# One block of a vision tower with mixture of experts on one core: loads, halves, the last groups and unread products reordered

## The edit

- **Loads.** The token groups are loaded two ahead: group g goes out when group g - 2 has landed. The attention weights come in three pieces, V (256 KB) behind group 3, Q and K (512 KB) behind group 4, the output weights (256 KB) behind group 5, each with its own semaphore.
- **Halves at a group's end.** The first half is now 334 tokens (three groups and one token), the second 258. K of the first half is made in the group loop, ahead of the last `value`; Q and K of the second half come behind the first `memory_den`.
- **Denominators.** They are made with the tokens on the partitions, so that epsilon, reciprocal and split work on tiles of 111 x 12 instead of 4 x 296; new `turn_den` transposes them back and ScalarE's `turn_copy` takes them out. One product instead of two then spreads them.
- **VectorE.** The bias `bo` is added to h earlier, ahead of the last `split_hnT`. The minimum and the feature of the second half stand between `invert_den(0)` and `row_max(0)`.
- **The last groups.** From t = 8 on VectorE does `residual` and `add_memory` of the last groups ahead of `rank`, `norm2` and `send`. GpSimd sends group t - 3 instead of t - 1.
- **Unread products.** `pass_time` is gone; `keep_busy` does seven products instead of five.

```diff
-HALF = T // 2
+HALF = GROUPS // 2 * G_ROWS + 1
...
-            sp.wait_ge(in_x[0], 16)
-            sp.dma_start(x_sb[:, 2, :, :], xT[2]).then_inc(in_x[2], 16)
-            sp.dma_start(w_sb[:, :, :, :], wqkvoT).then_inc(in_w, 16)
-            sp.wait_ge(in_x[1], 16)
-            for g in range(3, GROUPS):
+            for g in range(2, GROUPS):
+                sp.wait_ge(in_x[g - 2], 16)
                 sp.dma_start(x_sb[:, g, :, :], xT[g]).then_inc(in_x[g], 16)
+                if g == 3:
+                    sp.dma_start(w_sb[:, 2, :, :], wqkvoT[:, 2, :, :]).then_inc(in_w[0], 16)
+                if g == 4:
+                    sp.dma_start(w_sb[:, 0:2, :, :], wqkvoT[:, 0:2, :, :]).then_inc(in_w[1], 16)
+            sp.dma_start(w_sb[:, 3, :, :], wqkvoT[:, 3, :, :]).then_inc(in_w[2], 16)
...
+                if t == GROUPS + 2:
+
+                    pe.wait_ge(w_hi_done, 3)
+                    pe.wait_ge(w_lo_done, 3)
+                    for n in range(2):
+                        project_in(1, n)
...
                     value(t - 3)
-            pe.wait_ge(h_copied, GROUPS)
-            for n in range(2, len(WIDE)):
-                project_in(0, n)
-            pe.wait_ge(w_hi_done, 3)
-            pe.wait_ge(w_lo_done, 3)
-            for n in range(len(WIDE)):
-                project_in(1, n)
...
-                for m in range(2):
-                    mm = pe.matmul(bank[PT_BANK][0:HEADS, 0:HALF], z_sb[:, m, :], sqT[:, m, half(hf)], start=(m == 0), stop=(m == 1))
+                for g in HALF_GROUPS[hf]:
+                    for m in range(2):
+                        mm = pe.matmul(bank[PT_BANK][0:ROWS[g], g * HEADS:(g + 1) * HEADS], sqT[:, m, cols(g)], z_sb[:, m, :],
+                                       start=(m == 0), stop=(m == 1))
                 mm.then_inc(den_in_psum, 1)
...
+            def turn_den(hf):
+
...
+                pe.wait_ge(den_done, hf + 1)
+                for n, g in enumerate(HALF_GROUPS[hf]):
+                    R = ROWS[g]
+                    tr = pe.transpose(bank[(PV_BANK, PT_BANK)[hf]][0:2 * HEADS, n * G_ROWS:n * G_ROWS + R],
+                                      den_split[0:R, g, :, :].bitcast(F32).rearrange("p s h -> p (s h)"), ident[0:R, 0:R])
+                tr.then_inc(denT_in_psum, 1)
...
-                pe.matmul(bank[PV_BANK][:, 0:HALF], head_rows_r[:, m, :], denT_hi[:, half(hf)], start=True, stop=False)
-                pe.matmul(bank[PV_BANK][:, 0:HALF], head_rows_r[:, m, :], denT_lo[:, half(hf)], start=False, stop=True).then_inc(gate_in_psum, 1)
-                pe.matmul(bank[6 + n % 2][:, 0:HALF], mem_bd[:, m, :], sqT[:, m, half(hf)],
...
-            def pass_time(o, passes):
-
-                for n in range(passes):
-                    pe.matmul(o, wp_sb[:, 0, 0:P], wp_sb[:, 0, :][:, 0:o.shape[-1]], start=True, stop=True)
...
-                pass_time(bank[WO_BANK][:, D:2 * D], 1)
+                if g == 0:
+                    pe.wait_ge(in_w[2], 16)
...
-                    pass_time(bank[ROUTER_BANKS[g]][:, 2 * P + 2 * EXPERTS:512], 2)
...
             memory_den(0)
+            pe.wait_ge(h_copied, GROUPS)
+            for n in range(2, len(WIDE)):
+                project_in(0, n)
+            for n in range(2, len(WIDE)):
+                project_in(1, n)
+            turn_den(0)
             pe.wait_ge(mask_set, 1)
             score(0)
             memory_den(1)
             score(1)
             memory(0)
+            turn_den(1)
...
                     if t == 3 and stage == turn_probs:
                         memory(2)
+                    if t == 3 and stage == score:
                         memory(3)
...
-            keep_busy(5)
+            keep_busy(7)
...
                     split_w(t - 1)
+                if t == GROUPS:
+                    act.wait_ge(in_attn, 96)
+                    act.activation(gate[:, :], gate[:, :], ACT.Exp, scale=-1.0).then_inc(gate_exp, 1)
+                if t == GROUPS + 1:
+                    copy_q(0)
+                    copy_q(1)
                 if 2 <= t <= GROUPS + 1:
                     copy_hnT(t - 2)
+                if t == GROUPS + 2:
+                    exp_q(0)
+                    exp_q(1)
+                    copy_k(0)
+                    copy_k(1)
                 if t >= 3:
                     copy_v(t - 3)
 
 
...
+            def turn_copy(hf):
+                act.wait_ge(denT_in_psum, hf + 1)
+                act.activation(denT[:, DEN_HALF[hf]], bank[(PV_BANK, PT_BANK)[hf]][0:2 * HEADS, 0:DEN_HALF[hf].stop - DEN_HALF[hf].start], ACT.Copy).then_inc(denT_done, 1)
+
             copy_q(2)
...
-            read_den(1)
+            turn_copy(0)
...
             softmax(0)
             copy_gate(0)
+            turn_copy(1)
             copy_gate(1)
...
-                if t == 2:
-                    copy_gate(2)
-                    copy_gate(3)
+                    if t == 2 and stage == copy_probsT:
+                        copy_gate(2)
+                    if t == 3 and stage == softmax:
+                        copy_gate(3)
...
+            dve.wait_ge(in_attn, 96)
+            full = GROUPS - 1
+            dve.tensor_tensor(h[0:G_ROWS, 0:full, :], h[0:G_ROWS, 0:full, :], bo_b[:, :].unsqueeze(1).broadcast_to([G_ROWS, full, D]), ALU.add)
+            then(dve.tensor_tensor(h[0:ROWS[full], full, :], h[0:ROWS[full], full, :], bo_b[0:ROWS[full], :], ALU.add))
+            q_min(0)
+            q_min(1)
             split_hnT(GROUPS - 1)
+            feature(0)
+            feature(1)
...
-            for n, (m, hf) in enumerate(WIDE):
-                dve.wait_ge(q_done, n + 1)
-                dve.tensor_scalar(qneg[:, m, half(hf)], qT[:, m, half(hf)], 0.0, None, ALU.min).then_inc(qneg_done, 1)
-            for n, (m, hf) in enumerate(WIDE):
-                dve.wait_ge(qexp_done, n + 1)
-                dve.scalar_tensor_tensor(out=sqT[:, m, half(hf)], in0=qT[:, m, half(hf)], scalar=0.0,
-                                         in1=qneg[:, m, half(hf)], op0=ALU.max, op1=ALU.add).then_inc(sq_done, 1)
...
+                even = hi if ROWS[hi - 1] == G_ROWS else hi - 1
+                dve.wait_ge(den_in_psum, hf + 1)
+                ins = dve.tensor_scalar(den[:, lo:even, :], bank[PT_BANK][0:G_ROWS, lo * HEADS:even * HEADS].rearrange("p (g h) -> p g h", h=HEADS),
+                                        1e-6, None, ALU.add)
...
                 dve.wait_ge(den_read, hf + 1)
-                then(dve.reciprocal(denT[:, half(hf)], denT[:, half(hf)]))
-                then(dve.tensor_copy(denT_hi[:, half(hf)], denT[:, half(hf)]))
-                dve.tensor_tensor(denT_lo[:, half(hf)], denT[:, half(hf)], denT_hi[:, half(hf)].bitcast(F32), ALU.subtract).then_inc(den_done, 1)
+                then(dve.reciprocal(den[:, lo:hi, :], den[:, lo:hi, :]))
+                then(dve.tensor_copy(den_split[:, lo:hi, 0, :], den[:, lo:hi, :]))
+                dve.tensor_tensor(den_split[:, lo:hi, 1, :], den[:, lo:hi, :], den_split[:, lo:hi, 0, :].bitcast(F32), ALU.subtract).then_inc(den_done, 1)
...
-            full = GROUPS - 1
-            dve.tensor_tensor(h[0:G_ROWS, 0:full, :], h[0:G_ROWS, 0:full, :], bo_b[:, :].unsqueeze(1).broadcast_to([G_ROWS, full, D]), ALU.add)
-            then(dve.tensor_tensor(h[0:ROWS[full], full, :], h[0:ROWS[full], full, :], bo_b[0:ROWS[full], :], ALU.add))
             invert_den(0)
+            q_min(2)
+            q_min(3)
+            feature(2)
+            feature(3)
             row_max(0)
+            invert_den(1)
             row_max(1)
-            invert_den(1)
-            for t in range(GROUPS + 7):
-                for lag, stage in ((5, residual), (4, add_memory), (1, row_max), (6, rank), (5, norm2), (6, send), (2, normalise)):
+            for t in range(GROUPS + 6):
+                if t < GROUPS + 2:
+                    order = ((5, residual), (4, add_memory), (1, row_max), (6, rank), (5, norm2), (6, send), (2, normalise))
+                elif t == GROUPS + 2:
+                    order = ((5, residual), (4, add_memory), (4, residual), (3, add_memory), (5, norm2), (6, rank), (6, send))
+                else:
+                    order = ((5, norm2), (4, residual), (6, rank), (6, send))
+                for lag, stage in order:
...
-            for t in range(GROUPS + 1):
+            for t in range(GROUPS + 3):
...
-                if t >= 1:
-                    send(t - 1)
+                if t >= 3:
+                    send(t - 3)
```

More of the change, by code:

```diff
@@ L168, in vit_tower @@
         in_ident = sem("in_ident")
-        in_w = sem("in_w")
+        in_w = [sem(f"in_w{n}") for n in range(3)]
         wp_hi_done = sem("wp_hi_done")
@@ L386, in project_in @@
                 m, hf = WIDE[n]
-                o, rows = bank[QK_BANK[n]][:, 0:HALF], slice(m * P, (m + 1) * P)
+                o, rows = bank[QK_BANK[n]][:, 0:WIDTH[hf]], slice(m * P, (m + 1) * P)
                 if which == 1:
```

98 lines of the change are left out of this document (56 added, 42 removed).

## The program it belongs to

```python
h = patches(images) @ W_proj.T + b_proj + pos_emb          # 16 images, 36 patches of 768 numbers -> 256
h = concat([cls_tok, h], axis=1)                           # 16 x 37 = 592 tokens
x = layernorm(h)
q, k, v = heads(x @ Wq.T), heads(x @ Wk.T), heads(x @ Wv.T)      # 4 heads of 64
attn = softmax(where(causal, q @ k.T, lowest)) @ v               # within one image
sq = elu(q) + 1
A_mem = (sq @ mem) / (sq @ z + 1e-6)
g = sigmoid(betas)
h = h + (g * A_mem + (1 - g) * attn) @ Wo.T + bo
x = layernorm(layernorm(h)) * ln_gamma + ln_beta
top_v, top_i = top_k(x @ router_w.T, 2)                          # 8 experts
# each (token, choice) goes to a slot of its expert in token order, 185 slots an expert, later ones dropped
y = (silu(xb @ w_gate.T) * (xb @ w_up.T)) @ w3.T                 # per expert, 1024 hidden
h = h + sum over the kept choices of softmax(top_v) * y
```

## Where the time went without the edit

| | |
|---|---|
| median of 3 runs | 249.59 us (247.74 to 249.91) |
| profiled execution, its own time | 245.9 us |
| its span, first to last instruction | 244.1 us |
| mean granted TensorE clock | 0.923 of full |
| TensorE matmul busy | 215.2 us, 88% of the span |
| VectorE, ScalarE busy | 88.9 us, 76.0 us |
| GpSimd busy | 47.2 us |

### Its profile

The page is one execution under the profiler, slowest core; times in us unless marked ns, Lnnn a source line. Parts: engine busy times, 40 slices in busy tenths (PEclk is TensorE's granted clock), DMA queues, the critical chain, the costliest instruction groups (busy, mean ns, idle before and its releaser), DMA issues.

```text
span 244.1 us, 3582 instructions
## 1 busy us (share of the span) xinstructions
PE 215.2 (88%) x1317; PEld 189.4 (78%) x1317; DVE 88.9 (36%) x285; ACT 76.0 (31%) x224; POOL 47.2 (19%) x46
## 2 busy tenths in 40 slices
PE   1929999699879768599999999999999999999970
PEld 0729988367657344299999999999999999999960
DVE  7557947987882444012311111111111111111120
ACT  3342337446630012115322332322222322222220
POOL 2013400000062445000004013031040040220404
PEclk9976999979995665979999999999999999999997
DMA  6956995520021211469048076094390670410101
GB/s 240 281 197 133 326 344 233 219 102 10 27 67 56 62 51 49 112 174 341 5 179 339 3 303 226 11 422 117 133 390 5 262 273 0 172 12 0 23 10 17
DMA packets 10465, 36.15 MB, mean 148 GB/s; under 512 B 3370, under 2 KB 6776, under 8 KB 8144
## 3 DMA queue, kind: packets, MB, share of 16 engines
q1 hardware_dynamic: 7680, 32.95, 37.3%
q0 software_dynamic: 2336, 2.13, 4.5%
q10 hardware_dynamic: 432, 0.85, 1.0%
HBM read 31.42 MB, written 5.35 MB: 151 GB/s over the span
## 4 chain that ended last, share of the span: by engine, by line
PE 71%; DVE 8%; DMA 7%; POOL 4%; issue 4%; ACT 3%; POOLq 1%; SPq 0%; ACTq 0%
PE bank L575 34%; PE bank L587 16%; DMA w_sb<-in 4%; PE bank L559 3%; POOL token_rows L1099 3%; PE bank L496 2%; DMA x_flat<-in 2%; PE bank L346 2%; PE bank L485 1%; PE bank L347 1%; PE bank L348 1%; PE bank L600 1%; PE bank L440 1%; ACT x_flat L733 1%; DMA token_rows<-rowbuf,dest 1%
## 5 line engine op out<-in xcount | busy, mean ns | idle before, releaser
L575 PE MATMUL bank<-xb,w 128*128 128x185 f32 x512 | 93.1, 326 | 1.1 <-ACT xb L779 1.1
L575 PEld LDWEIGHTS bank<-xb,w 128*128 128x128 f32 x512 | 83.5, 193 | 1.6 <-issue 1.2
L1062 DVE TENSOR_TENSOR hid<-bank,sg 128x185 f32<-128x185 f32 x64 | 22.5, 351 | 115.9 <-ACT sg L791 115.9
L587 PE MATMUL bank<-hid,w 128*128 128x185 f32 x256 | 50.2, 319 | 0.0
L791 ACT ACTIVATE sg<-bank 128x185 f32<-128x185 f32 x64 | 20.9, 327 | 90.8 <-PE bank L575 90.8
L1116 POOL DMA_INDIRECT out<-yw,slot_token x16 | 23.8, 1490 | 119.9 <-ACT yw L811 110.7
L587 PEld LDWEIGHTS bank<-hid,w 128*128 128x128 f32 x256 | 42.1, 189 | 0.0
L346 PE MATMUL bank<-wp_hi,x_hi 128*111 128x256 f32 x36 | 11.9, 330 | 4.4 <-DVE x_lo L866 4.4
L1099 POOL DMA_INDIRECT token_rows<-rowbuf,dest x12 | 11.6, 967 | 19.6 <-DVE dest L1016 17.4
L346 PEld LDWEIGHTS bank<-wp_hi,x_hi 128*111 128x111 f32 x36 | 7.2, 201 | 5.2 <-issue 5.2
L347 PE MATMUL bank<-wp_lo,x_hi 128*111 128x256 f32 x36 | 11.0, 306 | 0.0
(11 more groups left out here) (146 smaller groups left out, 259.4 us busy)
## 6 DMA issues: line engine op xcount, KB each, us to landing
w<-in SPq DMA_DIRECT2D x8, 2048.0 KB, 10.7
w<-in SPq DMA_DIRECT2D x8, 1024.0 KB, 4.8
x_flat<-in SPq DMA_DIRECT2D x6, 333.0 KB, 8.4
token_rows<-rows_in SPq DMA_DIRECT2D x1, 1728.0 KB
rows_in<-token_rows SPq DMA_DIRECT2D x8, 144.0 KB
w_sb<-in SPq DMA_DIRECT2D x1, 1024.0 KB, 9.8
wp_sb<-in ACTq DMA_DIRECT2D x2, 384.0 KB, 5.0
out<-h SPq DMA_DIRECT2D x5, 111.0 KB
```

The lines of the kernel that those rows point to most:

```text
L575: mm = pe.matmul(o, w[:, part, k, :], xb[b][:, k, :], start=(k == 0), stop=(k == KD - 1))
L587: mm = pe.matmul(bank[YT_BANK[k]][:, 0:NS], w3[e % 2][:, fc, k * P:(k + 1) * P], hid[:, step % 4, :], start=(fc == 0), stop=(fc == FC - 1))
L1062: dve.tensor_tensor(hid[:, step % 4, :], bank[GU_BANK[step % len(GU_BANK)]][:, NS:2 * NS], sg[:, step % 2, :], ALU.mult).then_inc(hid_done, 1)
```

## A guess before measuring

TensorE bounds the kernel from 103.59 us, untouched; gains lie ahead, where VectorE bounds 57.06 to 71.65 and nothing does to 97.73. Loads 1.45, head 2.7, loop and tail 5.9, experts 0: 10.0 us off 249.59 gives 239.6, range 234.0 to 245.5.

## Measured

Change in run time: -5.5%.

The changed kernel's median is 238.29 us (four runs, 234.59 to 241.53) against 248.67 for the kernel before (four runs, 246.88 to 249.91). The forecast was 239.6, a gain of 10.0; the medians differ by 10.4. The ratio of the two kernels' times is 0.9449 (95% interval 0.9357 to 0.9541); of 248.67 us that is a gain of 13.7, to 235.0.

The account below looks back on a forecast made before the run.

Parts of the forecast that it names:

- Loads: Ahead of the third embedding group: 435 KB less lands before ScalarE's weights wait ends, 1.45 us earlier, bounds 0 and 2.6.
- Head: First Q projection to first `attend`: shorter VectorE chain brings the first `attend` 2.7 us earlier, bounds 1.2 and 4.2.
- the first one: Rival, low clock: without unread products TensorE has more gaps from 57.06 on and loses the clock; 247.3 us, chance 0.15.
- the sentence that TensorE now has fewer gaps there: Head, 47.00 to 57.06: clock was 0.83, and fewer TensorE gaps were taken to favour the upper part, towards 4.2 us.
- Loop and last groups: Loop gains 0.61 us; from 71.65 VectorE's new order, then eight sends at 1.24 us; 5.9 us gained, bounds 3.5 and 7.9.
- Start of the experts: Behind the last send: seven wide products leave the gap about as it is; 0 us, bounds -1.9 and +1.9.
- Unread products: In the loop up to 71.65, bound by VectorE: removing them, 0.6 us of TensorE a step, was taken to give nothing.
- The sum: Whole kernel: 1.45 + 2.7 + 5.9 + 0 = 10.0 us gained, off the median 249.59 to 239.6.
- The second rival: High clock: fewer gaps keep it at 1.00 through the last groups; 12.6 us gained, 237.0 us, chance 0.2.

Follow-up runs that it names:

- the run with both edits: Changed kernel with two sends of GpSimd moved between its powers and ScalarE's split of the third group's patches ahead of the V weights: 232.22 us, ratio 0.9348.
- the five fillers' run: Changed kernel with five wide products ahead of the experts, as before, instead of seven: 235.29 us, ratio 0.9470.

## Afterwards

### Why the prediction was right

**Loads: right, with the clock on top.** The third embedding group starts 17.37 - 15.85 = 1.52 us earlier, forecast 1.45. The wait for the weights is as forecast (near 5, 4.83); the idle time ahead of that group is less than forecast (near 3, 1.69), since the group before it ends at 14.16 and not at 12.98. The first Q projection gains 2.2: the kernel before had half clock from 15.2 to 22.2, the changed one full clock, and this term was not in the sum. By the rule of the Trainium skill ("DMA: Bandwidth & Descriptors", "Why a DMA increments its semaphore by 16 and not by 1") a load of 111 rows runs on 3 engines, and the forecast, which let group 2 queue behind such loads, would by it have put the term nearer 0. The profile does not agree on the term: position and bias do land late, used at 11.30, but the weights came 1.52 us earlier, near what the bytes ahead of them give, and group 2 was there by 12.06, when SyncE asked for group 4. What held group 2 until 14.07 was the fixed order on ScalarE: with its split put first it began at 12.02 in the run with both edits.

**Head: right at full clock.** First softmax at +12.45 forecast, +12.52 measured; first `attend` +20.2 forecast, +20.03 in the five fillers' run and 20.0 in the eight other profiles of the new head without the low stretch. The term is 3.0 us, forecast 2.7 (the forecast read 22.87 for the old head, from a start at 33.15; the first Q projection starts at 32.98). At most 1.8 of it is the kernel before's own half clock from 49.4 to 52.9, half of that stretch. Which part of the new head (halves, denominators, bo) gives how much, no run separates. The forecast's bounds of 1.2 and 4.2 come out at 1.4 and 4.4 by its own numbers (13.85 - 12.45 and 5.7 - 1.3), which changes nothing. In the changed kernel's own profile it was a loss of 1.7. No rival had this: the first one placed the low clock behind 57 us and gave it to the missing unread products, and it came at 44.8, ahead of their place. The step that failed is the sentence that TensorE now has fewer gaps there and that this speaks for the upper part: by its busy time it had none (13.63 of 13.63 us), and the clock was 0.56.

**Loop and last groups: right.** From `residual` of group 3 to the last power 10.9 us forecast, 83.03 - 72.36 = 10.7 measured; the eight sends 9.9 forecast, 92.83 - 83.03 = 9.8 measured. The last stretch gave 5.6 us in the changed kernel, 6.35 in the five fillers' run; the loop ahead of it gave 0.71 there, 0.61 forecast, and lost 1.2 where the clock was still low at its start. What the working did not say is how far its two parts need each other: 3.8 of the 6.8 us come only from both.

**Start of the experts: 0 forecast.** The gap behind the last send grew by 0.5 us, and the first 24 products take 5.68 or 4.01 us by the clock, inside the bounds of 1.9 either way. The fillers do not set it.

**Unread products: nothing forecast, about nothing found** in the new order (ratios 0.9416 with, 0.9449 without). The kernel before was 2.3 us slower without them, though over half of its profile's loss lies ahead of their place; back in the last groups alone, on top of both edits, they cost 4.4.

**The sum.** At full clock in the head the profiled gain is 244.1 - 230.4 = 13.7 us: loads 2.4, head 3.0, loop 0.7, last groups 6.35, start of the experts -0.5 + 1.7. That is also the gain by the ratio (13.7). Both profiled executions lie about 3 us below their kernels' medians (245.9 and 248.67, 232.23 and 235.29), so their difference can stand for that of the medians. The forecast's 10.0 lacks 0.9 at the loads, most of it clock, 0.3 of the head, 1.2 of loop and tail, and 1.2 behind it. The changed kernel's profile, with the head at half clock, gives 244.1 - 239.7 = 4.4. The median of four lies between, so that 239.6 is so near 238.29 owes something to two misses of opposite sign, and the base, 249.59 in the forecast, came out at 248.67. The second rival (237.0) is nearer than the forecast to the 235.0 of the ratio, but not for its reason: in the last groups the clock was 0.59 there.

**Open.** Why the clock falls near 45 us in some executions is not settled. The changed kernel and the five fillers' run issue the same instructions up to the last groups, with the same two waits of TensorE between 30 and 45 us (0.60 and 0.47 us in each), and one lost the clock where the other kept it. The Trainium skill ("TensorE: Matmul & The Clock Gate", "Why this matters for your kernels") ties a drop in mid-kernel to idle gaps; no such gap stands ahead of this drop. The Trainium skill ("TensorE: Matmul & The Clock Gate", "What's actually happening") says that the gate follows how busy the engine has been; by the profile's busy time TensorE was busy for 14.52 of the 15.00 us ahead, so read with that measure the rule would have kept the clock, and the row does not bear it out. Whether the profile's busy time is what the gate goes by, no run here shows. The row, of the changed kernel:

```profile
30.00:45.00 15.00, 14.52 (x117) 13.26 (x118) 9.86 (x36) 7.76 (x26) 0.24 (x1) 0.99 0.79 292
```

### What to carry to other kernels

When a serial chain and a queue of stores share the last stage, put the chain's steps first on every engine that both pass through: here VectorE's order and GpSimd's place of the sends were worth 6.8 us together, and some 2.7 and nothing clear alone. Before sizing a load's wait by bytes, look at which instruction of the fixed order the transfer's reader stands behind. Filler products must be priced at the clock that they will run at: where the clock stays half, they are twice as long (1.22 us in place of 0.61 here) and stand on the path.

### What the runs showed of the hardware that was not expected

- A TensorE without a gap in its busy time can run at half clock: 13.63 of 13.63 us busy at 0.56, and the same instructions at 1.00 in 8.59 us in the five fillers' run.
- The clock's level differs between executions of the same instructions; between the profiles of the changed kernel and the five fillers' run it moved the head by 4.7 us (24.71 and 20.03) and the experts' first 24 products by 1.67 (5.68 and 4.01).
- Eight indirect stores in a row keep a pace of 1.245 us, less than half of the 2.7 us that one takes to land.
